# Attention scores from stacked operands, or as three 32-row matmuls a head in two row tiles

### What is the reference?

```python
def _L1_gnn_ref(x, spatial_encoding, edge_encoding, Wq, Wk, Wv, bv, Wo, bo):
    q = (x @ Wq.T).reshape(b, n, NUM_HEADS, HEAD)      # 12 heads of 32
    k = (x @ Wk.T).reshape(b, n, NUM_HEADS, HEAD)
    v = (x @ Wv.T + bv).reshape(b, n, NUM_HEADS, HEAD)
    scores = jnp.einsum('bqhd,bkhd->bhqk', q, k) * scale + bias
    p = softmax(where(any(scores != 0), scores, -inf))
    out = jnp.einsum('bhqk,bkhd->bqhd', p, v).reshape(b, n, h)
    return out @ Wo.T + bo
...
x = _layernorm(x + _L0_gnn_ref(x, adj, ...))
x = _layernorm(x + _L1_gnn_ref(x, adj, adj, ...))
x = _layernorm(x + _L2_gnn_ref(x, adj, ...))
x = _layernorm(x + _L3_gnn_ref(x, adj, ...))
```

### What was edited?

Q and K stay where they are evicted, in one tensor for each of L1 and L3 (hi and lo of both). The stacks, their DMA steps and their semaphores are gone. Each head's scores are three accumulating matmuls of 32 rows. A block's six heads are those of two of the four 32-partition groups, three from each; matmuls alternate between the two groups, and each group's scores go to a PSUM bank of their own. VectorE's addition is therefore two instructions of three heads in place of one of six, and heads stand in another order in the probabilities, which the context matmuls look up. The first scores of a layer wait for the evictions of Q and K, and the evictions of Q and K wait for the scores of the same layer in the turn before.

```diff
-        qk_hi = [sb(f"qk_hi{n}", [P, C, T], F16) for n in range(2)]
-        qk_lo = [sb(f"qk_lo{n}", [P, C, T], F16) for n in range(2)]
-        stack = [sb("stack_q", [P, HEADS, T], F16), sb("stack_k", [P, HEADS, T], F16)]
+        qk = {kind: sb(f"{kind}_qk", [P, 4, C, T], F16) for kind in ("L1", "L3")}
+        Q_HI, Q_LO, K_HI, K_LO = range(4)
...
+        def place_of(head):
+            return C * (head % 4) + head // 4
+        def scores_of(tile):
+            return tile[:, :].rearrange("p (r x) -> p r x", r=2)[:, :, 0:C * P].rearrange("p r (c n) -> p r c n", n=P)
...
-                    for third in thirds:
-                        for r in range(4):
-                            sp.dma_start(stack[n][32 * third:32 * third + 32, r:HEADS:4, :],
-                                         src[32 * r:32 * r + 32, :, :]).then_inc(a_stacked[kind].sem, 16)
...
+                elif kind not in G and base == "S" and job == first_of(kind, "S0", "S1", "S2", "S3"):
+                    tile_free(kind, job, turn, "Q", "K")
...
-                        pe.wait_ge(a_stacked[kind].sem, a_stacked[kind].at(kind, last_stacked, turn))
...
-                    for h in range(HB):
-                        head = HB * (b % 2) + h
-                        mm = pe.matmul(tile[:, h * P:(h + 1) * P], stack[0][0:96, head, n], stack[1][0:96, head, n],
-                                       start=True, stop=True)
+                    for c in range(C):
+                        for m, (q, k) in enumerate(((Q_HI, K_HI), (Q_HI, K_LO), (Q_LO, K_HI))):
+                            for r in range(2):
+                                group = slice(32 * (2 * (b % 2) + r), 32 * (2 * (b % 2) + r) + 32)
+                                mm = pe.matmul(tile[:, 512 * r + c * P:512 * r + (c + 1) * P], qk[kind][group, q, c, n],
+                                               qk[kind][group, k, c, n], start=(m == 0), stop=(m == 2))
                     mm.then_inc(full, 1)
...
-                        others = [(*last_before(kind, job + ".hi", turn, f"S{b}"), f"S{b}") for b in range(4)]
-                        readers = [(k, j, t) for k, t, j in others]
+                        readers = [(kind, f"S{b}", before) for b in range(4)]
...
-                    edges = adj_of[kind][:, b // 2:b // 2 + 1, :].to_broadcast([P, HB, P])
-                    dve.scalar_tensor_tensor(sc[:, b % 2], edges, 2.0 if kind == "L1" else 1.0,
-                                             heads_of(ps.tile(kind, job)), ALU.mult, ALU.add)\
-                       .then_inc(ps.reader(kind, job), 1)
+                    edges = adj_of[kind][:, b // 2:b // 2 + 1, :].to_broadcast([P, C, P])
+                    for r in range(2):
+                        add = dve.scalar_tensor_tensor(sc[:, b % 2, C * r:C * r + C, :], edges,
+                                                       2.0 if kind == "L1" else 1.0,
+                                                       scores_of(ps.tile(kind, job))[:, r], ALU.mult, ALU.add)
+                    add.then_inc(ps.reader(kind, job), 1)
```

More of the change, by code:

```diff
@@ L98 @@
     --L2:C0 ---L3:X1.hi -L1:Q ---L3:X1.lo ---L3:S3.max ---L3:xb ---L3:S2.exp --L2:C0.ctx ---L3:S3.exp ---L3:P0
[L99 to L112, removed]
@@ L113 @@
-    L0:mL1 -L1:T.lo L0:mL1.hi -L1:Y L0:mL1.lo --L3:Q.stack_lo L0:mR1
+    --L2:C0.stats ---L3:X2 ---L3:X3 -L1:xb L0:masks -L1:Q.hi ---L3:X2.hi ---L3:P0.out --L2:C0.root -L1:K -L1:Q.lo
+    ---L3:X3.hi --L2:C0.shift ---L3:X2.lo --L2:C0.norm --L2:T0 -L1:K.hi --L2:T0.relu ---L3:X3.lo ---L3:P1 -L1:K.lo
+    L0:I ---L3:P1.out --L2:T0.hi ---L3:T --L2:T0.lo ---L3:T.hi --L2:S1 ---L3:T.lo --L2:S1.max --L2:hr1 L0:I.hi
+    --L2:S1.exp --L2:hr1.out --L2:S1.delta L0:I.lo --L2:hr1.bias --L2:hl1 --L2:S1.diag ---L3:Y --L2:X1 --L2:hl1.out
@@ new lines @@
+    ---L3:Y.res --L2:X1.mask ---L3:Y.stats --L2:hs1 --L2:hs1.out -L1:S1 -L1:S1.add ---L3:Y.root ---L3:Y.shift
+    -L1:S1.max --L2:C1 ---L3:Y.norm -L1:S1.exp -L1:S0 --L2:C1.ctx L0:mL0 -L1:S0.add -L1:X1 L0:mL0.hi --L3:load
+    -L1:X1.hi L0:mR0 -L1:S0.max --L2:C1.stats --L2:C1.root --L2:C1.center -L1:V --L2:C1.apply L0:mR0.hi -L1:X1.lo
+    L0:mL0.lo L0:mR0.lo -L1:S0.exp --L2:F.res L0:U0 --L2:F.stats L0:U0.mask -L1:X0 -L1:S2 --L2:F.root -L1:V.out
+    -L1:X0.hi --L2:F.shift -L1:V.hi L0:H0 L0:U0.add -L1:X0.lo -L1:S2.add ---L3:store L0:U0.exp -L1:S3 -L1:S2.max
@@ L114 @@
+    --L2:F.norm L0:H0.out -L1:S3.add L0:U0.adj -L1:S3.max --L3:I -L1:V.lo --L3:I.hi --L3:I.lo -L1:S2.exp L0:C0
+    L0:C0.ctx -L1:S3.exp -L1:P0 L0:C0.stats --L3:Q -L1:X3 -L1:X2 L0:C0.root --L3:Q.hi -L1:P0.out -L1:X3.hi
+    L0:C0.shift -L1:X2.hi -L1:X3.lo --L3:K L0:C0.norm --L3:K.hi -L1:X2.lo L0:T0 --L3:Q.lo L0:T0.relu --L3:K.lo
+    -L1:P1 --L3:V -L1:P1.out L0:T0.hi -L1:T L0:T0.lo --L3:V.out -L1:T.hi L0:mL1 -L1:T.lo L0:mL1.hi -L1:Y L0:mL1.lo
+    L0:mR1
 """
@@ L334, in graph_stack_kernel @@
         staging = [sc[:, :, :, :].rearrange("p b h n -> p (b h n)")]
-        staging += [s[:, :, :].rearrange("p h t -> p (h t)").bitcast(F32) for s in stack]
+        staging += [s[:, :, :, :].rearrange("p s c t -> p (s c t)").bitcast(F32) for s in qk.values()]
         staging = [s[:, 0:C * D].rearrange("p (c o) -> p c o", c=C) for s in staging]
@@ L392, in graph_stack_kernel @@
         a_hi = of_each(a_kinds, "hi", parts("hi", "I", "Q", "K", "V", "X0", "X1", "X2", "X3", "T"))
-        a_stacked = {kind: Signal(sem(f"{kind}_stacked"), {kind: [(step, step, 16 * (8 if "hi" in step else 4)) for step in (
-            "Q.stack_hi", "Q.stack_lo", "K.stack_hi", "K.stack_lo")]}) for kind in a_kinds}
         a_vlo = of_each(a_kinds, "vlo", {"x": "V.lo"})
@@ L706, in do @@
                     b = int(l)
-                    if job == first_of(kind, "S0", "S1", "S2", "S3"):
-                        last_stacked = last_of(kind, "Q.stack_hi", "Q.stack_lo", "K.stack_hi", "K.stack_lo")
-                        pe.wait_ge(a_stacked[kind].sem, a_stacked[kind].at(kind, last_stacked, turn))
                     n = slice(b // 2 * P, (b // 2 + 1) * P)
-                    for h in range(HB):
-                        head = HB * (b % 2) + h
-                        mm = pe.matmul(tile[:, h * P:(h + 1) * P], stack[0][0:96, head, n], stack[1][0:96, head, n],
-                                       start=True, stop=True)
+                    for c in range(C):
[4 more added lines that the diff above has]
+                                               qk[kind][group, k, c, n], start=(m == 0), stop=(m == 2))
                     mm.then_inc(full, 1)
@@ L733, in do @@
                         at = h * (HD + 1)
-                        pe.matmul(tile[:, at:at + HD + 1], pt_hi[:, h, :], v_hi[:, g, h, :], start=True, stop=False)
-                        pe.matmul(tile[:, at:at + HD], pt_hi[:, h, :], v_lo[:, g, h, :], start=False, stop=False,
+                        n = place_of(h)
+                        pe.matmul(tile[:, at:at + HD + 1], pt_hi[:, n, :], v_hi[:, g, h, :], start=True, stop=False)
+                        pe.matmul(tile[:, at:at + HD], pt_hi[:, n, :], v_lo[:, g, h, :], start=False, stop=False,
                                   skip_group_check=True)
-                        mm = pe.matmul(tile[:, at:at + HD + 1], pt_lo[:, h, :], v_hi[:, g, h, :],
+                        mm = pe.matmul(tile[:, at:at + HD + 1], pt_lo[:, n, :], v_hi[:, g, h, :],
                                        start=False, stop=True)
@@ L766, in normalise @@
                 a.then_inc(norm.sem, 1)
-            hi_of = {"mL": (m_hi[0], DESCALE), "mR": (m_hi[1], DESCALE), "Q": (qk_hi[0], DESCALE / TEMPER),
-                     "K": (qk_hi[1], DESCALE), "T": (t_hi, 1.0)}
+            hi_of = {"mL": (m_hi[0], DESCALE), "mR": (m_hi[1], DESCALE), "T": (t_hi, 1.0)}
+            for kind in a_kinds:
+                hi_of[(kind, "Q")] = (qk[kind][:, Q_HI], DESCALE / TEMPER)
+                hi_of[(kind, "K")] = (qk[kind][:, K_HI], DESCALE)
             def do(kind, job, part, turn):
@@ L782, in do @@
                 if part == "hi" and (base in ("I", "mL", "mR", "Q", "K") or job == "T"):
-                    dst, scale = ((g["ht_hi"] if g else a_ht_hi), 1.0) if base == "I" else hi_of[base]
+                    dst, scale = ((g["ht_hi"] if g else a_ht_hi), 1.0) if base == "I" else hi_of[(kind, job) if job in ("Q", "K") else base]
                     before = turn.before()
@@ L795, in do @@
                     elif job in ("Q", "K"):
-                        others = [(*last_before(kind, job + ".hi", turn, f"S{b}"), f"S{b}") for b in range(4)]
-                        readers = [(k, j, t) for k, t, j in others]
+                        readers = [(kind, f"S{b}", before) for b in range(4)]
+                        if kind == "L1" and not turn.from_on(1):
+                            act.wait_ge(weight_split, len(WEIGHTS))
                     else:
@@ L929, in _ @@
             lo_of = {"mL": (m_hi[0], m_lo[0], DESCALE), "mR": (m_hi[1], m_lo[1], DESCALE),
```

(9 more changed lines are left out.)

### What does the profiler show before the change?

One profiled execution on the slowest core, in us unless ns is written; L12 is line 12 of the kernel. 1 busy time (PEld: TensorE's weight loads), 2 busy tenths in 40 slices (PEclk: granted clock), 3 DMA queues, 4 the chain that ended last, 5 costly groups with the idle time before them and its releaser, 6 DMA issues.

```text
span 3330.7 us, 74999 instructions
## 1 busy us (share of the span) xinstructions
PE 3007.3 (90%) x27392; PEld 2281.2 (68%) x27392; DVE 2520.3 (76%) x5398; ACT 1640.7 (49%) x3413; POOL 670.1 (20%) x654
## 2 busy tenths in 40 slices
PE   3599999999999999999999999999999999999974
PEld 2467777777777777677777767777776777777753
DVE  4467787778778778777878877877877877787763
ACT  3334554555455455455455545545545545554542
POOL 0122222122122122212212212211222221221210
PEclk7899999999999999999999999999999999999986
DMA  6101111111111111111111111111111111111100
GB/s 189 26 25 47 43 38 41 42 39 36 47 42 34 45 41 36 42 47 36 39 43 41 33 48 42 34 45 40 37 40 44 38 40 42 40 35 47 34 23 24
DMA packets 244254, 142.13 MB, mean 43 GB/s; under 512 B 29312, under 2 KB 243840, under 8 KB 243840
## 3 DMA queue, kind: packets, MB, share of 16 engines
q1 hardware_dynamic: 243840, 136.70, 15.5%
HBM read 48.50 MB, written 12.58 MB: 18 GB/s over the span
## 4 chain that ended last, share of the span: by engine, by line
PE 60%; DVE 23%; issue 9%; ACT 3%; DVEq 3%; SPq 1%; DMA 1%; POOL 0%; ACTq 0%; POOLq 0%
PE ps L543 46%; PE ps L672 4%; DVE sc L1149 3%; PE ps L570 3%; PE ps L721 2%; DVEq L918 2%; DVE L_small L915 2%; DVE pt_lo L1157 2%; DVE L_h_l L1024 1%; PE ps L661 1%; DVE L_h_l L1009 1%; DVE L_neg_max L1136 1%; ACT h_s L826 1%; PE ps L713 1%; DVE L_h_l L1051 1%
## 5 line engine op out<-in xcount | busy, mean ns | idle before, releaser
L543 PE MATMUL ps<-w_hi,L_ht_hi 128*128 128x384 f16 x1536 | 505.4, 329 | 31.7 <-issue 26.4
L861 ACT ACTIVATE sc<-sc,L_neg_max 128x128 f32<-128x128 f32 x1536 | 471.2, 389 | 75.4 <-DVE L_neg_max L1136 75.4
L543 PE MATMUL ps<-w_lo,L_ht_hi 128*128 128x384 f16 x1536 | 504.2, 328 | 0.0
L543 PE MATMUL ps<-w_hi,L_ht_lo 128*128 128x384 f16 x1536 | 504.0, 328 | 0.0
L1284 POOL TENSOR_TENSOR L_small<-L_small,neg_half 128x2 f32<-128x2 f32 x192 | 145.1, 756 | 1477.0 <-DVE L_small L1204 812.5
L543 PE MATMUL ps<-a_ht_hi,w_hi 128*128 128x256 f16 x1152 | 316.6, 275 | 10.0 <-DVE a_ht_lo L956 4.7
L543 PE MATMUL ps<-L_ht_hi,w_hi 128*128 128x256 f16 x1152 | 317.1, 275 | 5.4 <-DVE L_ht_lo L963 3.5
L543 PE MATMUL ps<-L_ht_lo,w_hi 128*128 128x256 f16 x1152 | 316.9, 275 | 0.0
L543 PE MATMUL ps<-L_ht_hi,w_lo 128*128 128x256 f16 x1152 | 316.8, 275 | 0.0
L543 PE MATMUL ps<-a_ht_lo,w_hi 128*128 128x256 f16 x1152 | 316.4, 275 | 0.0
L543 PE MATMUL ps<-a_ht_hi,w_lo 128*128 128x256 f16 x1152 | 316.1, 274 | 0.0
(11 more groups left out here) (146 smaller groups left out, 7749.8 us busy)
## 6 DMA issues: line engine op xcount, KB each, us to landing
stack_q<-qk_hi SPq DMA_DIRECT2D x512, 48.0 KB, 2.0
stack_k<-qk_hi SPq DMA_DIRECT2D x512, 48.0 KB, 1.9
adj<-adj SPq DMA_DIRECT2D x128, 128.0 KB, 2.2
x<-x SPq DMA_DIRECT2D x32, 384.0 KB, 3.1
stack_k<-qk_lo SPq DMA_DIRECT2D x256, 48.0 KB, 2.0
stack_q<-qk_lo SPq DMA_DIRECT2D x256, 48.0 KB, 1.9
out<-x SPq DMA_DIRECT2D x32, 384.0 KB, 2.5
adjt<-adj_t SPq DMA_DIRECT2D x32, 128.0 KB, 2.2
```

The lines of the kernel that those rows point to most:

```text
L543: mm = pe.matmul(tile, a(k), b(k), start=(k == 0 and n == 0), stop=(k == C - 1 and n == 2))
L861: e = act.activation(sc[:, b % 2, h, :], sc[:, b % 2, h, :], ACT.Exp, bias=neg_max[kind][:, b, h:h + 1])
```

### What were the times without the change?

| what | value |
|---|---|
| time, median of 3 runs | 3339.05 us (3336.84 to 3345.06) |
| profiled execution: its own time, and its span | 3332.41 us, 3330.7 us |
| TensorE matmuls busy | 3007.3 us (90%), 27392 matmuls |
| TensorE weight loads | 2281.2 us (68%) |
| VectorE busy | 2520.3 us (76%), 5398 instructions |
| ScalarE, GpSimd busy | 1640.7 us (49%), 670.1 us (20%) |
| score matmuls (96 rows by 128 columns) | 1536, 128.7 us, mean 222 ns |
| addition of the edges (line 1149) | 256, 242.1 us, mean 946 ns |
| DMA issues into the stacks | 1536 of 48 KB, 1.9 to 2.0 us to landing |
| mean granted TensorE clock | 0.964 |

### Faster or slower?

Slower: a run takes 0.52% more time than it did.

The changed kernel takes 3357.5 us (median), the kernel before in the same runs 3336.84 us: a ratio of 1.0052, 95% interval 1.0039 to 1.0065, so 17 to 21 us slower. One run of 4516.77 us, in which the chip granted TensorE a mean clock of only 0.65, is left out.

A forecast was written before the change was run, and what follows sets the result against it. The prediction took TensorE's own time to bound the kernel. Its terms, 43 for row-tile pairs - 20 for transfers + 12 for the split addition + 15 for tiling changes, made 50 us more: 3389 us, range 3335 to 3480.

The forecast's parts named there:

- What bounds the kernel: Whole kernel: TensorE carries the chain that ended last (60%, VectorE 23%), so its own time must be saved.
- Row tiles side by side: Score matmuls on TensorE: 4608 of 32 rows, run as 2304 pairs every 56 ns, 129 us against 86, 43 us more.
- Changing the tiling: TensorE, twice a block: the array empties when its tiling changes, 84 us at most, of which 15 counted.
- the transfers: 1536 stack transfers removed; TensorE waited for them three times, 30.3 us in all, of which 20 us counted back.
- VectorE's split addition: VectorE's addition cut in two: 0.2 us in 256 blocks, 51 us of work, 12 us at its chain share.
- every microsecond of TensorE's added work was put on the path in full: TensorE's score blocks: the 43 us for pairs and 15 us for tiling changes entered the sum undiminished.
- The way to a faster kernel: Matmuls every 25 ns, VectorE's halves hidden, transfer waits and as much again saved: about 3310 us; faster had chance 0.13.

### Why was the prediction right and where it was wrong?

The forecast was 3389 us, 3335 to 3480, and slower with a chance of 0.75. The direction, slower, was right and 3357.5 us lies in the range, but of the 50 us forecast only 17 to 21 came.

**Main cause.** The change does two things that pull against each other. Three 32-row matmuls a head in place of one of 96 rows cost 44 to 51 us: with one 96-row matmul a head and no stacks, all else as changed, the kernel (which leaves out the products with lo halves) took 3306.46 us, with the row tiles 3357.5 us. Taking the stack transfers away gave 26 to 29 us: that same kernel stands at 0.9921 of the kernel before (3335.75 us in the same runs). The difference is the 17 to 21 us measured.

**What bounds the kernel.** That TensorE's own time decides was right in the main: its busy time grew by 72.7 us, its share of the chain that ended last from 60% to 68%.

**Row tiles side by side, 43 us.** Right in mechanism and in size: two matmuls of different row tiles start together and a pair follows every 56 ns, so a block's nine pairs fill 0.504 us where six matmuls filled 0.336, 0.17 us in 256 blocks, 43 us; two blocks in each turn that stand back to back overlap, which takes off some 6 us. With the nine of one tile ahead of the nine of the other the kernel took 80 us more than the one before in the one run made, so without the overlap the change would have cost far more. The Trainium skill, TensorE: Matmul & The Clock Gate, Part 3 (Packing small matmuls), says that matmuls in distinct row groups run concurrently; these two traces agree, with 0.46 us between first and last start when the tiles alternate and 0.75 us when they do not.

**Changing the tiling, 15 us.** Too small by itself: a change to the full array and back costs 0.20 us, shown by one 128-row matmul set into each block, which cost 29 to 32 us more than a 32-row one in its place. A loop turn holds seven stretches of score blocks; at 0.19 to 0.20 us each the changed kernel carries 43 to 45 us of it in 32 turns. The Trainium skill, TensorEngine Tiling (Array Packing), Key Properties, says that changing the tiling mode drains the engine; the runs are in keeping with it, and put 0.09 us before a block and 0.10 us after it.

**Where the sum failed.** Of the 50 us forecast, 58 were put at the row tiles (43 for the pairs, 15 for the tiling changes), and the transfers and VectorE's split addition together took 8 off (20 less 12). The runs showed 44 to 51 us and 26 to 29 us in their place. So 18 to 21 us of the miss lie in the transfers and the addition, and 7 to 14 us in the row tiles, all to the same side.

**The larger step that failed: the transfers and the split addition.** The transfers were put at 20 us of the 30.3 us that TensorE waited for them, with no reason given for holding a third back. All of it returned: the three waits at the start and the end are gone, and a turn between them takes 95.53 us without the stacks and 95.61 with them. The 26 to 29 us are net of the addition. That was put at 12 us, from 0.2 us a block and VectorE's share of the chain; but two halves overlap to 1.01 us against 0.95 for one instruction, and in the kernel before they cost 3 to 5 us.

**The other step that failed: every microsecond of TensorE's added work was put on the path in full.** Pairs and tiling changes add some 2.5 us to a turn, 80 us in 32, but a turn grew by 1.49 us (95.53 to 97.02) and the time by 44 to 51 us. The rest fell where TensorE was held up anyway: its wait for VectorE's h_s shrank from 59.3 to 51.2 us, the one for ScalarE's exponentials from 25.2 to 17.9, and TensorE's idle time in all by 20.3 us; the remaining 9 to 16 us do not show as idle time, and part of them is seen in a block that took 0.50 us for 0.336 us of matmuls without the row tiles and 0.61 with them. Two errors thus cancelled in large part, by luck: switching was undercounted, absorption not counted, and 58 us stood against 44 to 51.

**The way to a faster kernel,** put at 3310 us, rested on a matmul started every 25 ns and on twice the transfers' waits coming back. A pair started every 56 ns, 28 ns a matmul, and once the waits came back, not twice; the tiling changes alone outweighed that.

### What carries over to other kernels?

Row tiles buy concurrency, but each change between row tiles and the full array costs TensorE some 0.1 us: put blocks of the same tiling next to each other (two blocks on different row groups even overlapped here), and count changes as well as matmuls. An operand packed by DMA so that one tall matmul replaces three short ones cost the critical engine nothing here while the transfers were hidden (a turn took 95.61 us with them and 95.53 without); look at what waits for them, here only start and end, to see what removing them can return. Work added to the bounding engine in front of a wait for another engine is partly free (here some 40% of it), so sum it by the places where it stands.

### What did the runs show of the hardware that was not expected?

Going from the full array to 32-row tiles and back cost 0.20 us around a single 128-row matmul, as much as three and a half pairs of 32-row matmuls at 56 ns. Two row tiles taken by turns start their matmuls in pairs, and a pair takes the 56 ns of one 96-row matmul. Nine matmuls of one row tile followed by nine of another spread over 0.75 us, less than seventeen steps of 57 ns (0.97 us): the second tile begins ahead of the end of the first. Two blocks of eighteen on different row groups, back to back, started all 36 within 0.76 us, where one block took 0.46. And two VectorE additions of 384 columns, 547 ns each, took 1.01 us together, only 0.06 us more than one of 768.
